# Cross-attention on one core: scores from projected queries and keys instead of a combined key matrix, in a new order of stages

### What is the reference?

```python
h = layernorm(x, gamma, beta)                    # x: 128 sequences x 64 x 128
Q = (h @ Wq).reshape(B, NQ, 16, 64)              # 16 heads of 64
K = (context @ Wk).reshape(B, NC, 16, 64)        # context: 128 x 64 x 96
V = (context @ Wv).reshape(B, NC, 16, 64)
attn = softmax(einsum('bihd,bjhd->bhij', Q, K)) * 64 ** -0.5
vals = einsum('bhij,bjhd->bihd', attn, V).reshape(B, NQ, 1024)
out = x + vals @ Wo + bo
```

### What was edited?

`g_sb` and the combined weights are gone. Queries and keys of all heads are projected (`project`, 256 tokens of two pairs, eight banks a turn, two 128-row halves of the heads in a bank), and the scores of one head and one sequence are one small f32 matmul on a quarter of the array: 64 rows by 64 columns, 64 columns moving. The program runs in turns of two pairs; a pair of pairs passes through eight stages, one a turn, and the five banks outside `ps_s` and `ps_o` are taken in a fixed order. The GpSimd splits the normalised queries in high and low parts.

```diff
-GP = 4
+GP = 2
+DEPTH = 8
+TURNS = GROUPS + DEPTH - 1
+LOOP = (DEPTH // 2, GROUPS // 2 - 1)
+LATE = (3, 2, 0, 1, 5, 7)
+SOON = (6, 4)
+PROJ_BANK = (2, 4, 0, 4, 4, 0, 2, 4)
+U_BANK = ((4, 3, 0, 1), (2, 4, 3, 1))
...
-            def scores(it, p):
-                g, r = p // GP % 2, p % GP
-                wait(pe, sub_done, it, p, lambda P: P)
...
-                for half in range(2):
-                    for s in range(2):
-                        tok = (2 * r + s) * NK
-                        last = nc.tensor.matmul(ps_s[64 * s:64 * s + 64, half, :], h_t[g][:, tok:tok + NK],
-                                                g_sb[g][:, HP * half:HP * half + HP, tok:tok + NK],
-                                                start=True, stop=True)
-                last.then_inc(s_done, 1)
...
-                    split_product(g_bank(i, like), a_hi[:, h, :], a_lo[:, h, :],
-                                  ct_hi[:, :], ct_lo[:, :]).then_inc(g_done, 1)
...
+            def project(g, k):
...
+                c = 2 * (k % 4)
+                dst = proj_bank(k)
+                for i in range(2):
+                    if k < 4:
+                        last = split_product(dst[:, i, :], wq_hi[:, c + i, :], wq_lo[:, c + i, :],
+                                             h_hi[g.parity][:, :], h_lo[g.parity][:, :])
+                    else:
+                        last = split_product(dst[:, i, :], wk_hi[:, c + i, :], wk_lo[:, c + i, :],
+                                             ct_hi[g.parity][:, :], ct_lo[g.parity][:, :])
+                last.then_inc(proj_sems(k)[0], 1)
...
+            def scores(g, r):
...
+                for c in range(HP):
+                    for par in range(2):
+                        rows = slice(64 * par, 64 * par + 64)
+                        for s in range(2):
+                            tok = slice(r * P128 + s * NQ, r * P128 + s * NQ + NQ)
+                            last = nc.tensor.matmul(ps_s[64 * s:64 * s + 64, par, c * NK:(c + 1) * NK],
+                                                    q_sb[g.parity][rows, c, tok], k_sb[g.parity][rows, c, tok],
+                                                    start=True, stop=True)
+                            if c == HP - 1:
+                                last.then_inc(s_done[r], 1)
...
+            def turn(n):
+                at(n, 2, queries)
+                at(n, 7, quad, 3)
+                at(n, 3, project, 3)
+                at(n, 3, project, 2)
+                at(n, 3, project, 0)
+                at(n, 3, project, 1)
+                at(n, 3, project, 5)
+                at(n, 2, keys)
+                at(n, 7, rows_of)
+                at(n, 3, project, 7)
+                if n.fixed in (3, 4):
+                    b_product(2 * n.fixed - 6)
+                at(n, 4, scores, 1)
+                at(n, 5, u_product, 0)
+                at(n, 2, project, 6)
+                at(n, 6, quad, 0)
+                at(n, 2, project, 4)
+                at(n, 6, quad, 1)
+                at(n, 5, u_product, 1)
...
+                at(n, 3, scores, 0)
+                at(n, 6, quad, 2)
```

More of the change, by code:

```diff
@@ L39 @@
 BANK = 512
+GP = 2
 PAIRS = SEQS // 2
-GP = 4
-GSEQ = 2 * GP
-GTOK = GSEQ * NK
 GROUPS = PAIRS // GP
-DTOK = 2 * P128
-BODY = 2 * GP
-ITERS = PAIRS // BODY
+GTOK = GP * P128
 WARM = 8
[L52 to L63, removed]
 QUADS = HEADS // 4
@@ L112, in g_count @@
[L112 to L134, removed]
+BLK = 32
+DEPTH = 8
[5 more added lines that the diff above has]
+U_BANK = ((4, 3, 0, 1), (2, 4, 3, 1))
@@ new lines, with __init__, back, parity @@
+HIGH = ((0, 1, 3, 2), (1, 3, 0, 2))
+LOW_DVE = ((0, 1), (1, 0))
+WHOLE = (3, 2)
+X_BANK, C_BANK, ROWS_BANK = 1, 1, 2
+class Turn:
+    def __init__(self, it, off):
+        self.it, self.off = it, off
+    def back(self, k):
+        return Turn(self.it, self.off - k)
+    @property
+    def parity(self):
+        return self.off % 2
+    @property
+    def fixed(self):
+        return self.off if self.it is None else None
+def live(g):
+    return g.it is not None or 0 <= g.off < GROUPS
+def at(n, stage, work, *args):
+    if live(n.back(stage)):
+        work(n.back(stage), *args)
@@ new lines, in wait, with number, run @@
+def wait(eng, s, g, per, plus=0):
+    if g.it is not None:
+        eng.wait_ge(s, g.it * (2 * per) + (per * g.off + plus))
+    elif min(per * g.off + plus, per * GROUPS) > 0:
+        eng.wait_ge(s, min(per * g.off + plus, per * GROUPS))
+def number(eng, g):
+    return g.off if g.it is None else eng.snap(2 * g.it + g.off)
+def run(eng, turn):
+    for n in range(DEPTH):
+        turn(Turn(None, n))
+    with eng.Fori(*LOOP) as it:
+        turn(Turn(it, 0))
+        turn(Turn(it, 1))
+    for n in range(2 * LOOP[1], TURNS):
+        turn(Turn(None, n))
@@ L159, in xattn_kernel @@
-        a_lo = sb("a_lo", [DC, HEADS, DQ], F32R)
+        wq_hi = sb("wq_hi", [P128, HP, P128], F32R)
+        wq_lo = sb("wq_lo", [P128, HP, P128], F32R)
+        wk_hi = sb("wk_hi", [DC, HP, P128], F32R)
+        wk_lo = sb("wk_lo", [DC, HP, P128], F32R)
         b_hi = sb("b_hi", [P128, QUADS, 3, DQ], F32R)
         b_lo = sb("b_lo", [P128, QUADS, 3, DQ], F32R)
-        c_in = sb("c_in", [NK, GSEQ, DC])
-        c_u = [sb(f"c_u{i}", [P128, GP, 2, DC]) for i in range(2)]
-        ct_hi = sb("ct_hi", [DC, GTOK], F32R)
@@ L165, in xattn_kernel @@
-        ct_lo = sb("ct_lo", [DC, GTOK], F32R)
-        h_t = [sb(f"h_t{i}", [DQ, GTOK]) for i in range(2)]
-        x_in = sb("x_in", [P128, GP, DQ])
+        b_fourth = [sb(f"b_fourth{i}", [DC, QUADS, DQ], F32R) for i in range(2)]
+        c_t = [sb(f"c_t{i}", [P128, GP, DC]) for i in range(2)]
+        c_blk = [sb(f"c_blk{i}", [P128, GP, 2, DC]) for i in range(2)]
+        ct_hi = [sb(f"ct_hi{i}", [DC, GTOK], F32R) for i in range(2)]
+        ct_lo = [sb(f"ct_lo{i}", [DC, GTOK], F32R) for i in range(2)]
@@ L168, in xattn_kernel @@
+        h_all = [sb(f"h_all{i}", [DQ, GTOK]) for i in range(2)]
+        h_hi = [sb(f"h_hi{i}", [DQ, GTOK], F32R) for i in range(2)]
+        h_lo = [sb(f"h_lo{i}", [DQ, GTOK], F32R) for i in range(2)]
+        x_in = [sb(f"x_in{i}", [P128, GP, DQ]) for i in range(2)]
         xn = sb("xn", [P128, GP, DQ])
-        p_sb = [sb(f"p_sb{i}", [P128, HEADS, NK]) for i in range(2)]
-        p_t = sb("p_t", [P128, 2, HEADS, BLK])
+        p_sb = [sb(f"p_sb{i}", [P128, HEADS, NK]) for i in range(4)]
+        p_t = [sb(f"p_t{i}", [P128, 2, HEADS, BLK]) for i in range(2)]
@@ L171, in xattn_kernel @@
         x_res = [sb(f"x_res{i}", [P128, 2, DQ]) for i in range(2)]
[L172 to L175, removed]
+        o_t = sb("o_t", [DQ, GTOK])
+        one = sb("one", [P128, 1])
+        rowmax = [sb(f"rowmax{i}", [P128, HEADS]) for i in range(2)]
+        rowsum = [sb(f"rowsum{i}", [P128, HEADS]) for i in range(2)]
+        rowinv = [sb(f"rowinv{i}", [P128, HEADS]) for i in range(2)]
@@ new lines, in xattn_kernel @@
+        u_hi_done, u_all_done, u_lo_dve, u_lo_pool, u_moved = (
+            [sem(f"{n}{r}") for r in range(GP)]
+            for n in ("u_hi_done", "u_all_done", "u_lo_dve", "u_lo_pool", "u_moved"))
+        u_done = [sem(f"u_done{c}") for c in range(CHUNKS)]
+        late_done, late_out, soon_done, soon_out = (
+            sem(n) for n in ("late_done", "late_out", "soon_done", "soon_out"))
+        xt_done, h_all_done, h_hi_done, h_lo_done = (
+            sem(n) for n in ("xt_done", "h_all_done", "h_hi_done", "h_lo_done"))
@@ L241, in wait @@
[L241 to L263, removed]
@@ L380, in _, with next_blocks, next_keys, next_x @@
-            run(sp, step, last=6)
+                                 v[THIRD * j:THIRD * (j + 1), :, 3, :]).then_inc(u_moved[r], 16)
+            def next_blocks(g):
+                for c in range(CHUNKS):
+                    wait(sp, u_done[c], g, 2, -2)
+                load_blocks(g)
+            def next_keys(g):
+                wait(sp, ct_done, g, 1, -1)
+                load_keys(g)
+            def next_x(g):
+                wait(sp, xn_done, g, GP, -GP)
+                load_x(g)
+            def store(g):
+                wait(sp, out_done, g, 1, 1)
+                sp.dma_start(o_dram[number(sp, g)], x_res[g.parity][:, :, :]).then_inc(o_stored[g.parity], 16)
@@ L381, in _ @@
+            run(sp, turn)
             for i in range(2):
-                sp.wait_ge(o_stored[i], 16 * (PAIRS // 4))
+                sp.wait_ge(o_stored[i], 16 * (GROUPS // 2))
         @block.gpsimd
@@ L430, in _, with queries_high, queries_low @@
-            run(pool, step, last=2)
+            def queries_high(g):
+                wait(pool, h_all_done, g, 1, 1)
+                wait(pool, late_done, g, len(LATE), -len(LATE) - 2)
+                nc.gpsimd.tensor_tensor(h_hi[g.parity][:, :], h_all[g.parity][:, :], one[:, :].to_broadcast([DQ, GTOK]),
+                                        ALU.mult).then_inc(h_hi_done, 1)
+            def queries_low(g):
```

(184 more changed lines are left out.)

773 lines of the change are left out of this document (243 added, 530 removed).

### What does the profiler show before the change?

One profiled execution on the slowest core, in us unless ns is written; L12 is line 12 of the kernel. 1 busy time (PEld: TensorE's weight loads), 2 busy tenths in 40 slices (PEclk: granted clock), 3 DMA queues, 4 the chain that ended last, 5 costly groups with the idle time before them and its releaser, 6 DMA issues.

```text
span 650.5 us, 12223 instructions
## 1 busy us (share of the span) xinstructions
PE 627.1 (96%) x3900; PEld 393.5 (60%) x3900; DVE 447.2 (69%) x656; ACT 440.5 (68%) x782; POOL 347.1 (53%) x275
## 2 busy tenths in 40 slices
PE   8997999999999999999999999999999999998876
PEld 8753655665566566656655665666566556654356
DVE  4366776776777667676867777686767767677750
ACT  5666767677677767776777677676767776775450
POOL 1235556575555746555574756547474745654450
PEclk9998999999999999999999999999999999998897
DMA  5403233414223341423324242332424243132221
GB/s 143 105 1 81 56 87 83 103 33 115 67 73 77 81 101 34 115 65 84 76 70 101 49 100 65 91 81 58 101 57 103 54 99 82 37 88 66 66 65 49
DMA packets 107686, 49.73 MB, mean 76 GB/s; under 512 B 31824, under 2 KB 107344, under 8 KB 107664
## 3 DMA queue, kind: packets, MB, share of 16 engines
q1 hardware_dynamic: 107088, 48.92, 31.0%
q10 hardware_dynamic: 576, 0.53, 0.3%
HBM read 19.66 MB, written 4.19 MB: 37 GB/s over the span
## 4 chain that ended last, share of the span: by engine, by line
PE 87%; DVE 6%; DMA 2%; issue 2%; ACT 1%; POOL 1%; SPq 0%; POOLq 0%; DVEq 0%
PE ps_r L837 19%; PE ps_s L785 16%; PE ps_r L679 11%; PE ps_r L680 9%; PE ps_r L681 9%; PE ps_o L679 7%; PE ps_o L681 7%; PE ps_o L680 6%; PE ps_r L686 1%; DVE rowmax L652 1%; PE ps_r L881 1%; PE ps_r L692 1%; DVE p_sb L656 1%; DVE p_t L622 1%; DVE u_sb L630 1%
## 5 line engine op out<-in xcount | busy, mean ns | idle before, releaser
L415 POOL TENSOR_TENSOR p_sb<-p_sb,rowinv 128x1024 f32<-128x1024 f32 x64 | 121.6, 1901 | 167.1 <-DVE rowinv L643 167.1
L426 POOL TENSOR_TENSOR u_sb<-u_all,u_sb 96x512 fp32r<-96x512 f32 x128 | 162.1, 1286 | 79.7 <-ACT u_all L471 79.7
L463 ACT ACTIVATE u_sb<-ps_r 96x512 fp32r<-96x512 f32 x256 | 131.3, 594 | 89.3 <-PE ps_r L837 89.3
L630 DVE TENSOR_TENSOR u_sb<-ps_r,u_sb 96x512 fp32r<-96x512 f32 x128 | 82.1, 681 | 109.7 <-ACT u_sb L463 109.7
L455 ACT ACTIVATE g_sb<-ps_r 128x512 f32<-128x512 f32 x240 | 143.5, 602 | 19.7 <-PE ps_r L681 17.1
L837 PE MATMUL ps_r<-p_t,c_u 32*96 32x512 f32 x1024 | 129.7, 620 | 8.5 <-DVE x_res L613 4.8
L785 PE MATMUL ps_s<-g_sb,h_t 128*64 128x512 f32 x512 | 125.3, 610 | 0.4 <-ACT h_t L448 0.4
L679 PE MATMUL ps_o<-u_sb,b_hi 128*128 128x256 f32 (+1 forms) x396 | 116.8, 295 | 2.0 <-DMA u_sb<-u_sb 2.0
L507 ACT ACTIVATE p_sb<-p_sb 128x1024 f32<-128x1024 f32 x64 | 67.8, 1060 | 71.1 <-DVE p_sb L656 71.1
L681 PE MATMUL ps_o<-u_sb,b_lo 128*128 128x256 f32 (+1 forms) x396 | 112.7, 285 | 0.0
L680 PE MATMUL ps_o<-u_sb,b_hi 128*128 128x256 f32 (+1 forms) x396 | 112.7, 285 | 0.0
(11 more groups left out here) (75 smaller groups left out, 631.9 us busy)
## 6 DMA issues: line engine op xcount, KB each, us to landing
u_sb<-u_sb SPq DMA_DIRECT2D x192, 128.0 KB, 2.4
c_u<-in_ctx SPq DMA_DIRECT2D x128, 48.0 KB, 2.0
x_in<-in_x SPq DMA_DIRECT2D x16, 256.0 KB, 3.0
x_res<-in_x SPq DMA_DIRECT2D x32, 128.0 KB, 2.2
out_x<-x_res SPq DMA_DIRECT2D x32, 128.0 KB, 2.2
c_in<-in_ctx SPq DMA_DIRECT2D x16, 192.0 KB, 3.4
g_sb<-in_L_xattn_Wq ACTq DMA_DIRECT2D x1, 512.0 KB, 5.3
g_sb<-in_L_xattn_Wo SPq DMA_DIRECT2D x1, 512.0 KB, 8.4
```

The costliest lines, as they stand in the source:

```text
L415: nc.gpsimd.tensor_tensor(probs[:, :, :], probs[:, :, :], rowinv[:, :].unsqueeze(2).to_broadcast([P128, HEADS, NK]), ALU.mult).then_inc(p_ ...
L426: nc.gpsimd.tensor_tensor(u_chunk(u_lo, p, c), u_all[n][:, :].rearrange("p (h q) -> p h q", q=BLK), u_chunk(u_hi, p, c).bitcast(F32), ALU. ...
L463: nc.scalar.activation(u_chunk(u_hi, p, c), u_bank(c), ACT.Copy).then_inc(u_hi_done, 1)
L630: nc.vector.tensor_tensor(u_chunk(u_lo, p, c), u_bank(c), u_chunk(u_hi, p, c).bitcast(F32), ALU.subtract).then_inc(u_lo_dve, 1)
```

### How long did it take before?

| | before |
|---|---|
| time, median of 3 runs | 653.98 us (650.82 to 655.92) |
| the profiled execution | 652.32 us |
| its span | 650.5 us |
| mean granted clock of TensorE | 0.985 |
| busy share of the span | PE 96%, PEld 60%, DVE 69%, ACT 68%, POOL 53% |
| the chain that ended last | PE 87%, DVE 6%, DMA 2%, issue 2%, ACT 1%, POOL 1% |
| HBM | 37 GB/s over the span |

### What happened to the run time?

Change in run time: -7.0%.

The changed kernel takes 607.2 us (median of 4 runs, 606.61 to 609.57), the kernel before 652.7 us (median of 4). The ratio is 0.9305, 95% interval 0.9256 to 0.9353.

A forecast was written before the change was run, and what follows sets the result against it. TensorE was taken as the bound; scores falling from 1.87 to 1.3 us a pair gain about 0.57 us a pair, 36 us in all, less a few us for waits, giving 619 us, range 585 to 656 us.

The forecast's parts named there:

- The bound: Whole kernel: TensorE sets the pace, busy 96% of the span, its groups idle for nothing between 210 and 500 us.
- 1.3 us for the small scores: Scores on TensorE: 64 instructions in 16 rounds of 61 ns, 1.0 us, taken as 1.3 us a pair instead of 1.87.
- some loss in issue: Small score matmuls on TensorE: the allowance that raised their cost from 1.0 to 1.3 us a pair.
- a few us: Amount given back from the gain for waits that the fixed order of banks would let through.
- the ends: Start and end of the kernel: little change, as combined-weight preparation and first fills go but eight stages fill and drain.
- Equal cost of the projections: Projections on TensorE: 24 matmuls of 0.12 us replace 12 of 0.23 us for the combined keys, 2.8 us a pair either way.
- The work of ScalarE and VectorE: Both engines: stays near 7 us a pair, under the 8.8 us that TensorE would then need.
- The overlap: Score matmuls: four array quarters run at once, inferred from U-product weight loads in four row groups, nearly four at a time.
- The prediction's rival: Small score matmuls do not overlap: 64 at 61 ns, 3.9 us a pair, about 784 us; chance of slower 0.14.
- What changes is the scores: TensorE's work per pair: only the scores, 1.87 us a pair, change; the U products and output products stay.

### Why was the prediction right, and where its account was short?

**The bound.** It said that TensorE sets the pace, since its groups sat idle for nothing over 290 us. That reading is right to 0.9 us, which one group (the U products) did sit idle. TensorE is the bound of the kernel before (9.40 us a pair) and of the changed one (8.70 us). With the small matmuls put through one quarter of the array at a time, which adds work to TensorE alone, the kernel took 733.7 us in place of 607.2 us: the scores grew by 2.08 us a pair, from their first start to what follows, and the pair by 2.07 us.

**The main cause.** The kernel is faster because the scores of a pair take 1.09 us of TensorE in place of 1.87 us, in a program that lets this time out of the end: with the wide score matmuls put back alone into the new program the kernel took 645.1 us, 38 us more. Of the 0.70 us a pair that the change saves, 0.60 us are the scores and 0.10 us the new program; 64 x 0.70 = 44.8 us accounts for the 45.5 us between the medians.

**The size of the term.** The prediction took 1.3 us for the small scores: 16 rounds of 61 ns, in which four quarters work at once, and "some loss in issue". A round took 68 ns, 1.09 us for all. The loss is there as well, but behind the scores: TensorE stands idle 0.2 to 0.28 us ahead of the next U product, once in two pairs. With it the scores cost 1.25 us a pair from their first start to the next start of another matmul, so that the term was nearly right. For waits the prediction meant to give back "a few us", for the fixed order of banks. No wait for a bank shows in the stretch from 120 to 540 us, and the forecast had only about 1 us for it (654 less 36 is 618). Of the 12 us from 619 to 607.2 us, 6 us are what the new program saves by itself, 0.10 us a pair, which the prediction put at nothing; 2 to 3 us are the scores, and about 1 us each the waits, the ends and the time of the kernel before (653.98 us then, 652.7 us beside the changed one).

**The projections and the ends.** Equal cost of the projections nearly held: 24 matmuls of 0.12 us for 12 of 0.23 us; with what follows each group they take 3.01 us a pair instead of 3.12 us. The ends are 48.9 us before and 48.0 us after. The work of ScalarE and VectorE stayed near 7 us a pair (441.9 and 458.5 us over 64).

**The overlap.** That the four quarters would run together it inferred from overlapping weight loads of four row groups. No row that it had shows two column halves at work together; that these overlap was a guess that came true. The same 64 instructions took 3.33 us in one quarter after another, 1.84 us with two column halves in use, and 1.09 us in all four. The Trainium skill, page "TensorE: Matmul & The Clock Gate", section "Measured speedup vs the span model", gives 3.07 times for four tiles of 32 rows with 512 columns. This case has 3.06 times for four tiles of 64 by 64 with 64 columns, about the same for another shape. The prediction's rival, 61 ns an instruction without overlap, was too dear: 52 ns, and 734 us rather than 784 us.

**The step that was missing.** "What changes is the scores" treated the new order of stages as neutral: work taken off a TensorE that is always busy would shorten the kernel by as much. For the old program that is false. With only the small scores put into it (each product over half of its rows, so that half of each sum is left out) the kernel took 664.6 us, 1.5% more than before. Two things hidden under a busy TensorE came out.

First, a ring of waits of 9.18 us from one U product to the next: copies of u, transposition, maximum, subtraction, exponential, copy of a projected bank. TensorE's own work had been 9.40 us a pair on average, and 9.18 to 9.35 us in three pairs of four, so that a pair became only 0.05 us shorter. Moving one copy of ScalarE ahead of the exponential, which takes the exponential out of the ring, brought 26 us (638.7 us).

Second, the length of the loop body: eight pairs with 64 score instructions each no longer stay loaded, and TensorE stops 2.0 to 2.4 us in each iteration. That cost 15 us, and is why this kernel is slower than the one before. The same body length put into the changed kernel cost 23 us (630.2 us).

The change avoids both with pairs spread over eight turns and a loop body of two turns. Alone, the shape of the scores makes the kernel 1.5% slower and the new program makes it 1.5% faster; together they make it 7% faster. By an estimate, the old program with the small scores and the moved copy would take about 619 us if it did not stop: 638.7 us less the 19.5 us that its five stops cost.

**What stays open.** Which of the new program's parts breaks the ring, the eight stages or the order on ScalarE, was not tried in the new program itself. The idle time behind the small scores was not tested either; it is gone, or 0.02 us, when the scores take 1.84 us or more, and its cause is not shown.

### What carries over to other kernels?

An engine that is busy all the time hides every ring of waits that is a little shorter than its own work. Before an estimate multiplies a saving by the number of steps, follow the chain from one use of a buffer to the next through the other engines' fixed orders, and compare its length with the new step, not the old one; do so for each kind of step, as a mean over unlike ones hides how little room the tightest has. And when a change trades few long instructions for many short ones, count the instructions of the loop body: here halving the body was part of the gain.

### What did the runs show of the hardware?

- **Small f32 matmuls on quarters.** 64 rows by 64 columns, 64 columns moving, two instructions each: 52 ns an instruction in one quarter, 29 ns with two column halves, 17 ns with four quarters in use, with a weight load of 134 ns for every one. The 64 loads of a pair fit into the same time (1.02 us).
- **Long loop bodies.** By the matmul records and as many weight loads, a body of the changed kernel has about 1,000 TensorE instructions, of the kernel before about 930, of the old program with small scores about 1,800, of the four-turn body about 2,000, waits not counted. The last two stop for 2 to 4 us per iteration and load instructions all through their loops; the first two do neither. The Trainium skill, page "Runtime: NRT & Kernel Launch", section "Instruction fetch mechanics", states a store of 2,048 instructions for TensorE, filled in blocks of 16 KiB, and a fetch before execution goes on when a branch leaves the current window of two pages. The runs agree with the blocks, as each packet of the instruction queue has 16,384 bytes, and put the limit between about 1,000 and 1,800 matmuls and loads. The words on a window of two pages do not fit a loop of some 1,000 instructions that neither stops nor loads, and there the measurement decides.
- **A stop can cost more than itself.** Behind four of the five stops of the old program with small scores, and behind all four of the four-turn body, the clock granted to TensorE fell. Old program with small scores, around the stop that ended at 172.86 us and behind the third, which ended at 329.00 us (us, PE busy, PEld, DVE, ACT, POOL, PEclk, DMA share, GB/s):

```profile
172.00:177.00 5.00, 4.14 (x20) 4.03 (x21) 3.19 (x9) 1.53 (x2) 2.52 (x3) 0.66 0.45 108
177.00:182.00 5.00, 4.92 (x88) 2.96 (x87) 1.19 (x2) 3.01 (x6) 3.78 (x5) 1.00 0.02 3
...
328.00:333.00 5.00, 3.91 (x28) 3.37 (x32) 3.40 (x9) 2.32 (x4) 2.56 (x3) 1.00 0.37 84
```

A mean of 0.66 is a stretch that is partly at the lower level, 1.2 GHz. The matmuls of the output product, 0.12 us from start to start otherwise and in the first 0.8 us behind the stop, are 0.21 us apart there:

```profile
173.85 0.42 PE L680 MATMUL ps_o<-u_sb,b_hi 128*128 128x256 f32 x1
174.07 0.42 PE L681 MATMUL ps_o<-u_sb,b_lo 128*128 128x256 f32 x1
```

Behind the third stop the clock stayed at its higher level:

```profile
329.00 0.36 PE L679 MATMUL ps_o<-u_sb,b_hi 128*128 128x256 f32 x1 [2.04 <-issue]
```

That stop, 2.04 us long, made its iteration 1.6 us longer; the four others, 2.08 to 2.40 us long, made theirs 3.1 to 3.5 us longer. In the four-turn body the granted clock was 0.66 over the 5 us behind each stop, and 15.4 us of idle time became 22 us.
